# Causal attention on eight cores: real keys and values for the first eight key tiles, token space for the other eight

## The chip, the cores and the metric

The kernel runs on the 8 cores of one Trainium2 chip, as one program with a different first row on each core. The metric is the device time in microseconds (us) of the slowest core, the median of the runs. The engines are TensorE (PE in the rows; PEld is its weight load), VectorE (DVE), ScalarE (ACT), GpSimd (POOL) and SyncE (SP, which only starts transfers). TensorE works at one of two clocks, 1.2 or 2.4 GHz; a row of the profile gives the clock that was granted as a share of the full one.

## The reference

A block of adaptive layer norm, causal attention and a feed-forward part with 4-bit weights. The feed-forward part isn't touched by the change.

```
h = layernorm(x) * (1 + ca) + sa                  # x: 2048 x 512
k, q, v = W_K[i] h, W_Q[i] h, W_V[i] h            # 16 heads i of width 128
scores = q . k, masked where key > query          # 2048 x 2048 per head
attn = softmax(scores / sqrt(128))
z = attn . v
x = x + ga * (W_O z)
h = layernorm(x) * (1 + cb) + sb
x = x + gb * rmsnorm(W_down (silu(W_gate h) * (W_up h)))
```

The six vectors sa, ca, ga, sb, cb, gb come from a product of a conditioning vector with a 512 x 3072 matrix; two of them are needed at the start and four at the end ("mod" jobs).

## The kernel before

**Who does what.** Core c computes query rows c, c+8, c+16, ... : NQ = 256 of the 2048. All cores see the same 16 key tiles of 128 tokens. At key tile k only `live(k)` = 256 - 16k of a core's queries per head can see a key, so tile 0 has 256 queries of a head and tile 15 has 16. Heads are worked in 8 pairs (g = 0 to 7), so a tile's moving operand has 2 live(k) = 512 to 32 columns.

**Precision.** Each operand is held as a high and a low part (f16, or fp32r for weights), and `split_matmul` (L65, L66, L67) makes a product out of three matmuls: high x high, low x high, high x low. "hi" and "lo" in a tile's name are those parts; "hi" is written by ScalarE, "lo" by VectorE as the rest.

**Token space.** No key and no value is ever computed. A query is taken back through the key weights, q' = W_K^T (W_Q h): job "q" (2 parts per pair, one per head), then job "qp" (4 parts per pair) and its copies `qf` (L844), a search for the largest element (`part_range` L1105, jobs "range" and "ranges"), a scale `q_scale` (L1133) and the two halves `qp_hi` (L854) and `qp_lo` (`key_space_lo`, L1141). Scores are then products of q' (512 long: 4 chunks of 128) with the tokens `hT`: 4 x 3 = 12 matmuls of 2 live(k) columns for each key tile. The value sums are taken over tokens too: `value_sums` gives u = sum of prob x token in four banks `ps_u`, 12 matmuls of 2 live(k) columns per tile, with the tokens in rows (`rows16`, turned back from hT on chip, 16 copies at L826). `u_hi`/`u_lo` (L892, L1184) are then multiplied by W_V (job "z", 24 matmuls of 256) and by W_O (job "out", 12 of 512).

**The order of the work.** It is written out by hand. Turn i = 0 to 8 has an S phase and a V phase, each a loop over the 16 key tiles. In S(i) TensorE makes the scores of pair i, ScalarE copies them to SBUF (`copy_scores`, L864), VectorE keeps the maximum (L1153). Between the phases stands a chain: TensorE turns the maxima (job "turn", L614), VectorE reduces (L1157) and builds a diagonal (L1161), TensorE spreads it (job "spread", L620), ScalarE copies it to `top_row` (L871). In V(i) VectorE subtracts `top_row` (`shift`, L1167) tile by tile, ScalarE takes two exponentials (L880, L881), VectorE takes the low part (`prob_lo`, L1173), GpSimd adds up the sums (L1526); TensorE meanwhile makes the value sums of pair i-1. In turn 1 the exponentials of pair 0 stand inside S(1). All other jobs are put behind key tiles by two tables:

```python
S_JOBS = {0: [("q", 0)], 2: [("qp", 0)], 3: [("sums", 0)], 4: [("qp", 1), ("z", 0)], 5: [("z", 1)], ...
V_JOBS = {0: [("turn", 0), ("range", 0)], 1: [("ranges", 0)], 2: [("spread", 0)]}
```

VectorE's share of them is in the tables `S_AFTER` and `V_AFTER`. The jobs write into two PSUM banks (`ps_x`) in turn, and a job waits until the one two before it has been read (`spare_bank`). Scores alternate between two other banks (`ps_s`).

**Weights.** A head's matrix (256 KB) is loaded into one of two raw buffers, and GpSimd splits it (`split_weight`: hi L1507, lo L1509). The last turn (8) makes the value sums of pair 7 beside 22 blocks of feed-forward weights, which are turned on TensorE (L695); then come z and output of pair 7, the second layer norm and the feed-forward part. In the seventh turn stand the second modulations (`second_mods`; the third of them is at L530).

## Time and profile before

| | us |
|---|---|
| median of 3 runs | 686.24 (685.96 to 687.33) |
| the profiled execution, whole | 684.89 |
| its span on the slowest core (core 6) | 682.8 |
| spans of the eight cores | 678.8 to 682.8 |
| TensorE busy | 610.1 (89%) |
| VectorE busy | 452.2 (66%) |
| ScalarE busy | 302.7 (44%) |
| GpSimd busy | 317.2 (46%) |

The span is what the engines' records cover, on the slowest core; the execution is 2.1 us longer. Busy time of TensorE is its matmuls; since they are pipelined, the distance from one start to the next is what one costs. A turn is best cut at the first `shift` behind a copy of `top_row`; the stretches below are cut there.

### The profile page before, as it was taken

The numbers are of one execution on the slowest core, as the hardware profiler recorded it, in microseconds if no ns is written. First come the engines' busy times: TensorE is split into PE (matmuls) and PEld (weight loads), VectorE is DVE, ScalarE is ACT, GpSimd is POOL, SyncE is SP. The second block draws the span as 40 slices with busy tenths as digits, with TensorE's granted clock in tenths as the row PEclk, the third lists the DMA queues.
The fourth block names the chain that finished last, engine by engine and source line by source line (L and its number), as shares of the span: only waits on it lengthen the run. The fifth ranks groups of instructions, "written<-read, shape, count | busy, mean of one in ns | idle before, by whom it ended". The sixth has DMA issues, their size and how long they took to land.

```text
span 682.8 us, 12446 instructions; the slowest of 8 cores (678.8 to 682.8 us)
## 1 busy us (share of the span) xinstructions
PE 610.1 (89%) x4734; PEld 453.5 (66%) x4734; DVE 452.2 (66%) x826; ACT 302.7 (44%) x667; POOL 317.2 (46%) x351
## 2 busy tenths in 40 slices
...
DMA packets 20378, 30.74 MB, mean 45 GB/s; under 512 B 4704, under 2 KB 7264, under 8 KB 20320
## 3 DMA queue, kind: packets, MB, share of 16 engines
...
## 4 chain that ended last, share of the span: by engine, by line
PE 58%; DVE 26%; ACT 7%; issue 5%; DMA 2%; POOL 1%; SPq 1%; DVEq 0%; POOLq 0%; ACTq 0%
DVE prob_lo L1173 7%; DVE score L1167 7%; PE ps_s L65 6%; PE ps_s L66 6%; PE ps_s L67 6%; PE ps_x L65 5%; PE ps_u L65 5%; PE ps_u L67 5%; PE ps_u L66 5%; PE ps_x L66 4%; PE ps_x L67 4%; DVE qp_lo L1141 3%; PE ps_s L695 2%; DMA x_in<-in_x 2%; DVE top L1153 2%
## 5 line engine op out<-in xcount | busy, mean ns | idle before, releaser
L65 PE MATMUL ps_s<-qp_hi,hT_hi 128*128 128x320 f16 (+15 forms) x512 | 137.9, 286 | 14.1 <-ACT score L864 13.1
L66 PE MATMUL ps_s<-qp_lo,hT_hi 128*128 128x320 f16 (+15 forms) x512 | 136.8, 284 | 0.0
L67 PE MATMUL ps_s<-qp_hi,hT_lo 128*128 128x320 f16 (+15 forms) x512 | 136.6, 284 | 0.0
L1526 POOL TENSOR_TENSOR acc<-acc,score 128x480 f32<-128x480 f32 (+14 forms) x120 | 107.5, 896 | 61.3 <-ACT score L881 50.3
L65 PE MATMUL ps_u<-prob_hi,rows 128*128 128x320 f16 (+15 forms) x512 | 132.5, 279 | 0.0
L66 PE MATMUL ps_u<-prob_lo,rows 128*128 128x320 f16 (+15 forms) x512 | 132.0, 279 | 0.0
L1153 DVE TENSOR_TENSOR top<-top,score 128x480 f32<-128x480 f32 (+14 forms) x120 | 66.8, 556 | 98.4 <-ACT score L864 97.6
L67 PE MATMUL ps_u<-prob_hi,rows 128*128 128x320 f16 (+15 forms) x512 | 131.6, 279 | 0.0
L864 ACT ACTIVATE score<-ps_s,q_back 128x512 f32<-128x512 f32 (+15 forms) x128 | 61.7, 486 | 131.5 <-PE ps_s L591 129.8
L1167 DVE TENSOR_TENSOR score<-score,top_row 128x512 f32<-128x512 f32 (+15 forms) x128 | 89.1, 705 | 24.5 <-ACT top_row L871 24.5
L880 ACT ACTIVATE prob_hi<-score 128x512 f16<-128x512 f32 (+15 forms) x128 | 54.7, 427 | 63.3 <-DVE score L1167 62.8
L1173 DVE TENSOR_TENSOR prob_lo<-score,prob_hi 128x512 f16<-128x512 f32 (+15 forms) x128 | 77.9, 612 | 5.9 <-ACT score L881 5.2
L65 PEld LDWEIGHTS ps_s<-qp_hi,hT_hi 128*128 128x128 f16 x512 | 50.3, 100 | 42.1 <-ACT score L864 20.6
L67 PEld LDWEIGHTS ps_s<-qp_hi,hT_lo 128*128 128x128 f16 x512 | 50.1, 99 | 20.0 <-issue 1.9
L67 PEld LDWEIGHTS ps_u<-prob_hi,rows 128*128 128x128 f16 x512 | 49.2, 98 | 18.6
L66 PEld LDWEIGHTS ps_u<-prob_lo,rows 128*128 128x128 f16 x512 | 49.3, 98 | 18.3 <-issue 2.0
L65 PEld LDWEIGHTS ps_u<-prob_hi,rows 128*128 128x128 f16 x512 | 49.5, 98 | 17.6 <-issue 1.4
L66 PEld LDWEIGHTS ps_s<-qp_lo,hT_hi 128*128 128x128 f16 x512 | 50.2, 99 | 15.3 <-issue 1.9
L881 ACT ACTIVATE score<-score 128x512 f32<-128x512 f32 (+15 forms) x128 | 53.3, 416 | 0.0
L1507 POOL TENSOR_SCALAR wo_hi<-w_raw 128x512 fp32r<-128x512 f32 x16 | 11.1, 694 | 59.7 <-PE ps_x L67 58.8
L1507 POOL TENSOR_SCALAR wv_hi<-w_raw 128x512 fp32r<-128x512 f32 x16 | 10.9, 682 | 56.8 <-PE ps_x L67 56.8
L695 PE MATMUL ps_s<-ident,wf 128*128 128x128 f32 x132 | 22.5, 305 | 11.4 <-POOL wf L1539 5.8
...
## 6 DMA issues: line engine op xcount, KB each, us to landing
...
```

The lines of the kernel that those rows point to most:

```text
L65: nc.tensor.matmul(dst, stat[0], mov[0], start=start, stop=False)
L66: nc.tensor.matmul(dst, stat[0], mov[1], start=False, stop=False)
L67: return nc.tensor.matmul(dst, stat[1], mov[0], start=False, stop=stop)
L695: last = nc.tensor.transpose(ps_s[:, w % 2, chunk(c)], wf[:, w % 2, chunk(c)], ident[:, :])
L864: nc.scalar.activation(tile_view(score, k), s_bank(n, k), ACT.Copy, scale=q_back[:, g % 2:g % 2 + 1]).then_inc(s_copied, 1)
L880: nc.scalar.activation(prob[0][:, at], score[:, at], ACT.Exp).then_inc(p_hi, 1)
L881: nc.scalar.activation(score[:, at], score[:, at], ACT.Exp).then_inc(e_ready, 1)
L1153: tt(top[:, :, STEP * k:], top[:, :, STEP * k:], tile_view(score, k), ALU.max).then_inc(top_step, 1)
L1167: tt(tile_view(score, k), tile_view(score, k), top_row[:, :, STEP * k:], ALU.subtract).then_inc(shifted, 1)
L1173: tt(prob[1][:, at], score[:, at], prob[0][:, at], ALU.subtract).then_inc(p_lo, 1)
L1507: nc.gpsimd.tensor_scalar(flat[0], raw[:, n % RAW, :], 1.0, 1.0, ALU.mult, ALU.mult).then_inc(w_hi, 1)
L1526: tt(acc[:, :, STEP * k:], acc[:, :, STEP * k:], tile_view(score, k), ALU.add).then_inc(acc_step, 1)
```

## The change

Two kinds of key tile. For tiles 0 to 7 ("near", NEAR = 8) the kernel now computes keys and values; tiles 8 to 15 ("far") stay in token space, and only for the later 128 queries (NFAR), as no others see them.

- **Job "kk"**, 4 parts per pair (2 heads x 2 halves of 512 tokens), each 12 matmuls of 512 columns with both sides f16: keys W_K h. For this W_K is turned on chip (job "kt", 2 parts of 8 transposes of 128, copied at L953 as 128x1024). Near scores are 6 matmuls of live(k) columns per tile.
- **Job "vv"**, 4 parts per pair, each 24 matmuls of 256: values W_V h for 256 tokens. Near value sums are 6 matmuls of live(k) per tile, straight into the bank of z.
- **Far tiles**: "qp" is now 2 jobs of 12 matmuls of 128 columns, read out straight into its halves; far scores and value sums still take 12 matmuls of 2 live(k) columns (256 to 32). "z" takes 24 matmuls of 128.
- **Scales.** The queries' range search (`part_range`, jobs "range", "ranges") is gone. Weights are instead scaled by a power of two from a bound on their norm: ScalarE squares each pair's Q, K and V matrices (`square`, 128x1024, three per turn), job "norm" sums, and nine tiny VectorE operations (`weight_scales`, `score_scales`, `value_scale`) give the scales. GpSimd now does three operations per pair of heads on 128x1024: scale, hi, lo. At the start a bound on the tokens is found as well (jobs "hb").
- **Weights** are loaded per pair (512 KB) into four raw buffers. **Jobs** rotate over three banks (two `ps_x` and one of `ps_u`). **Pair 0's exponentials** are taken in V(0). Only tiles 8 to 15 are turned back to rows, all in V(0). In the last turn the far tiles come first, and the third modulation stands in V(7).

```diff
+NEAR = 8
+FAR = STEP * NEAR
+NFAR = NQ - FAR
...
-S_JOBS = {0: [("q", 0)], 2: [("qp", 0)], 3: [("sums", 0)], 4: [("qp", 1), ("z", 0)], 5: [("z", 1)], 6: [("z", 2)],
-          7: [("z", 3)], 8: [("q", 1)], 9: [("out", 0)], 10: [("qp", 2)], 11: [("out", 1)], 12: [("qp", 3)], 13: [("out", 2)],
-          14: [("out", 3)]}
...
-V_JOBS = {0: [("turn", 0), ("range", 0)], 1: [("ranges", 0)], 2: [("spread", 0)]}
...
+S_JOBS = {1: [("vv", 0)], 3: [("vv", 1)], 4: [("z", 0)], 5: [("vv", 2)], 6: [("sums", 0)], 7: [("vv", 3)], 9: [("out", 0)],
+          10: [("out", 1)], 11: [("out", 2)], 12: [("out", 3)], 13: [("kt", 0)], 14: [("kt", 1)]}
+S_JOBS_FIRST = {2: [("kk", 2)], 3: [("kk", 3)], 6: [("qp", 0)], 7: [("qp", 1)], 9: [("norm", 0)], 14: [("kt", 0)], 15: [("kt", 1)]}
+V_JOBS = {0: [("turn", 0), ("q", 0)], 2: [("spread", 0)], 3: [("q", 1)], 5: [("kk", 0)], 7: [("kk", 1)], 8: [("norm", 0)], 9: [("kk", 2)],
+          11: [("kk", 3)], 13: [("qp", 0)], 14: [("qp", 1)]}
+V_JOBS_BEFORE_LAST = {0: [("turn", 0)], 2: [("spread", 0)], 5: [("vv", 0)], 7: [("vv", 1)], 9: [("vv", 2), ("mod", 2)], 11: [("vv", 3)]}
...
-RAW = 2
...
+RAW = 4
...
+        def square(m, g):
...
+            nc.scalar.activation(square_junk[:, :], raw[:, n % RAW, :, :].rearrange("p h d -> p (h d)"), ACT.Square,
+                                 accum_out=squares[:, job % 2, at:at + 1]).then_inc(squared, 1)
...
+        def turn_keys_weight(g, part):
+            bank = spare_bank(("kt", g, part)).bitcast(F16)
+            pe.wait_ge(w_split["K"], g + 1)
+            for n in range(PAIR * DC):
+                last = nc.tensor.transpose(bank[:, chunk(n)], w_k[part][:, n // DC, n % DC, :], ident_h[:, :])
+            last.then_inc(kt_turned, 1)
...
+        def own_keys(g, part):
+            half, j = divmod(part, PAIR)
+            bank = spare_bank(("kk", g, part))
+            pe.wait_ge(kt_copied, 2 * (g + 1))
+            for c in range(DC):
...
+                at = slice(half * HALF * P, (half + 1) * HALF * P)
+                last = split_matmul(nc, bank, [w[:, j, c, :] for w in w_t], [part[:, c, at] for part in hT], c == 0, c == DC - 1)
+            last.then_inc(kk_ready, 1)
...
+            if k < NEAR:
+                for j in range(PAIR):
+                    if k % HALF == 0:
+                        pe.wait_ge(kk_lo, 4 * g + PAIR * (k // HALF) + j + 1)
+                    split_matmul(nc, bank[:, j, :], [part[:, k // HALF, j, keys(k % HALF)] for part in kk],
+                                 [q[:, j, STEP * k:] for q in qT], j == 0, False)
...
-            tt(u_slot(1, g, c), ps_u[:, c, :], u_slot(0, g, c).bitcast(F32), ALU.subtract).then_inc(u_lo, 1)
...
+        V_AFTER = {1: [(query_lo, 1, 1)], 6: [(own_keys_lo, 1, 0)], 8: [(scales, 1, None)], 9: [(own_keys_lo, 1, 1)],
+                   12: [(own_keys_lo, 1, 2)], 14: [(own_keys_lo, 1, 3)],
+                   15: [(key_space_lo, 1, 0), (key_space_lo, 1, 1)]}
...
+                pool.wait_ge(w_scale_ready, g + 2 if m == "V" else g + 1)
...
+                nc.gpsimd.tensor_scalar(flat, flat, w_column(g, m), 1.0, ALU.mult, ALU.mult).then_inc(w_scaled, 1)
```

Where the instructions stand now. On VectorE, a usual V phase before, from the shift of tile 4 on (`shift` is L1167, `prob_lo` L1173; `key_space_lo` L1141 is the only other work):

```order
L1167 TENSOR_TENSOR score<-score,top_row 128x384
L1173 TENSOR_TENSOR prob_lo<-score,prob_hi 128x448
L1167 TENSOR_TENSOR score<-score,top_row 128x352
L1173 TENSOR_TENSOR prob_lo<-score,prob_hi 128x416
L1141 SCALAR_TENSOR_TENSOR qp_lo<-qf,q_scale,qp_hi 128x1024 x2
L1167 TENSOR_TENSOR score<-score,top_row 128x320
L1173 TENSOR_TENSOR prob_lo<-score,prob_hi 128x384
```

The end of the same phase now (L1344 is the shift, L1350 prob_lo, L1306 the low half of a key part, L1312 that of the far queries):

```order
L1344 TENSOR_TENSOR score<-score,top_row 128x64
L1350 TENSOR_TENSOR prob_lo<-score,prob_hi 128x128
L1306 SCALAR_TENSOR_TENSOR kk_lo<-ps_u,k_evict,kk_hi 128x512
L1344 TENSOR_TENSOR score<-score,top_row 128x32
L1350 TENSOR_TENSOR prob_lo<-score,prob_hi 128x96
L1350 TENSOR_TENSOR prob_lo<-score,prob_hi 128x64
L1306 SCALAR_TENSOR_TENSOR kk_lo<-ps_x,k_evict,kk_hi 128x512
L1350 TENSOR_TENSOR prob_lo<-score,prob_hi 128x32
L1312 SCALAR_TENSOR_TENSOR qp_lo<-ps_x,k_evict,qp_hi 128x4x128
L1312 SCALAR_TENSOR_TENSOR qp_lo<-ps_u,k_evict,qp_hi 128x4x128
```

Four key parts, nine scale operations and the far queries have come into a phase that held two operations beside its shifts; all read banks that TensorE fills in the same phase.

On ScalarE, the passage from an S phase to a V phase before:

```order
L864 ACTIVATE score<-ps_s,q_back 128x64
L864 ACTIVATE score<-ps_s,q_back 128x32
L871 ACTIVATE top_row<-ps_x 128x512
L880 ACTIVATE prob_hi<-score 128x512
L881 ACTIVATE score<-score 128x512
```

and now (L990 copies scores, L953 the turned key weights, L935 squares, L997 is top_row):

```order
L990 ACTIVATE score<-ps_s,q_back 128x64
L953 ACTIVATE wt_hi<-ps_u 128x1024
L990 ACTIVATE score<-ps_s,q_back 128x32
L953 ACTIVATE wt_lo<-ps_x 128x1024
L935 ACTIVATE square_junk,squares<-w_raw 128x1024 x3
L960 ACTIVATE qT_hi<-ps_u,q_evict 128x256
L997 ACTIVATE top_row<-ps_x 128x512
L1006 ACTIVATE prob_hi<-score 128x512
L1007 ACTIVATE score<-score 128x512
```

The copy of `top_row`, which releases VectorE's first shift, now stands behind three squares and a query's high half.

On GpSimd (POOL), in S(0), behind the last low halves of tokens (L1672 scales, L1674 and L1676 split):

```order
L1699 TENSOR_TENSOR hT_lo<-h_139,hT_hi 128x512 x16
L1672 TENSOR_SCALAR w_raw<-w_raw,w_scale 128x1024
L1674 TENSOR_SCALAR wq_hi<-w_raw 128x1024
L1676 TENSOR_TENSOR wq_lo<-w_raw,wq_hi 128x1024
L1672 TENSOR_SCALAR w_raw<-w_raw,w_scale 128x1024
L1674 TENSOR_SCALAR wk_hi<-w_raw 128x1024
L1676 TENSOR_TENSOR wk_lo<-w_raw,wk_hi 128x1024
```

Before, the same place held `wq_hi`, `wq_lo`, `wk_hi`, `wk_lo` of one head, 128x512 each, and nothing ahead of them needed a scale.

## Rows read from the trace of the kernel before

**Rows 1.** The page: share of an engine, chain that ended last, two costly groups.
```profile
PE 610.1 (89%) x4734; PEld 453.5 (66%) x4734; DVE 452.2 (66%) x826; ACT 302.7 (44%) x667; POOL 317.2 (46%) x351
...
PE 58%; DVE 26%; ACT 7%; issue 5%; DMA 2%; POOL 1%; SPq 1%; DVEq 0%; POOLq 0%; ACTq 0%
...
L1167 DVE TENSOR_TENSOR score<-score,top_row 128x512 f32<-128x512 f32 (+15 forms) x128 | 89.1, 705 | 24.5 <-ACT top_row L871 24.5
...
L1173 DVE TENSOR_TENSOR prob_lo<-score,prob_hi 128x512 f16<-128x512 f32 (+15 forms) x128 | 77.9, 612 | 5.9 <-ACT score L881 5.2
```

**Rows 2.** Windows between first shifts, core 6.
```profile
92.80:140.90 48.10, 42.19 (x339) 29.65 (x336) 33.72 (x61) 27.59 (x63) 26.29 (x30) 0.96 0.11 29
140.90:208.10 67.20, 63.95 (x507) 45.64 (x507) 45.12 (x74) 26.70 (x62) 32.87 (x35) 0.95 0.20 51
...
270.90:337.00 66.10, 62.22 (x502) 44.47 (x500) 46.23 (x77) 26.46 (x62) 32.10 (x32) 0.97 0.13 33
...
404.90:468.40 63.50, 61.00 (x504) 44.26 (x503) 42.44 (x74) 26.86 (x63) 25.95 (x28) 1.00 0.18 55
468.40:549.60 81.20, 75.54 (x532) 52.91 (x530) 47.14 (x83) 24.10 (x56) 25.57 (x26) 0.90 0.16 53
549.60:682.80 133.20, 108.80 (x807) 85.80 (x804) 87.91 (x176) 67.61 (x158) 70.87 (x92) 0.91 0.03 9
```

**Rows 3.** Timeline of TensorE: start, us, operation, idle before and its releaser.
```profile
291.32 0.37 PE L66 MATMUL ps_s<-qp_lo,hT_hi 128*128 128x480 f16 x1
291.52 0.37 PE L67 MATMUL ps_s<-qp_hi,hT_lo 128*128 128x480 f16 x1
...
294.01 0.36 PE L65 MATMUL ps_s<-qp_hi,hT_hi 128*128 128x448 f16 x1 [2.11 <-ACT score L864]
...
562.53 0.22 PE L66 MATMUL ps_u<-prob_lo,rows 128*128 128x128 f16 x1
562.59 0.22 PE L67 MATMUL ps_u<-prob_hi,rows 128*128 128x128 f16 x1
...
622.65 0.28 PE L66 MATMUL ps_x<-u_last_lo,wv_hi 128*128 128x256 f32 x1
622.77 0.28 PE L67 MATMUL ps_x<-u_last_hi,wv_lo 128*128 128x256 f32 x1
```

**Rows 4.** Timeline of VectorE and ScalarE in turn 3's V phase.
```profile
264.21 0.69 DVE L1157 TENSOR_REDUCE most<-ps_x 128x4 f32<-128x512 f32 x1 [1.13 <-PE ps_x L614]
...
267.25 0.15 DVE L1131 TENSOR_SCALAR q_back<-range_a 128x1 f32<-128x1 f32 x1
...
270.92 1.80 DVE L1167 TENSOR_TENSOR score<-score,top_row 128x512 f32<-128x512 f32 x3 [3.31 <-ACT top_row L871]
...
280.13 3.89 DVE L1141 SCALAR_TENSOR_TENSOR qp_lo<-qf,q_scale,qp_hi 128x1024 f16<-128x1024 f32 x2
...
293.29 1.22 ACT L864 ACTIVATE score<-ps_s,q_back 128x512 f32<-128x512 f32 x2
```

**Rows 5.** Single lines of the program: count, then min, median and max in ns.
```profile
L1184 DVE TENSOR_TENSOR u_lo<-ps_u,u_hi x24: 658/680/686, 171.9 to 514.7; 128x512 fp32r<-128x512 f32 x24
...
L1507 POOL TENSOR_SCALAR wq_hi<-w_raw x16: 613/617/1255, 15.4 to 428.0; 128x512 fp32r<-128x512 f32 x16
...
L1509 POOL TENSOR_TENSOR wq_lo<-w_raw,wq_hi x16: 1261/1270/2511, 16.1 to 428.7; 128x512 fp32r<-128x512 f32 x16
...
L1039 ACT ACTIVATE junk<-ps_u x2: 597/597/597, 676.7 to 677.4; 128x512 f32<-128x512 f32 x2
...
L826 ACT ACTIVATE rows<-ps_u x16: 1015/1028/1062, 75.9 to 107.0; 128x1024 f16<-128x1024 f16 x16
```

**Rows 6.** Timeline of GpSimd (POOL) at the start.
```profile
73.15 5.04 POOL L1515 TENSOR_TENSOR hT_lo<-h,hT_hi 128x512 f16<-128x512 f32 x4 [3.21 <-DVE h L1088]
```

**Rows 7.** Timeline of TensorE: the third modulation job in turn 7's S phase.
```profile
525.81 3.71 PE L530 MATMUL ps_x<-c_silu,wm_a 128*128 128x1 f32 x32
529.38 6.43 PE L530 MATMUL ps_x<-c_silu,wm_b 128*128 128x1 f32 x32
```

More of the change, by code:

```diff
@@ L80 @@
-S_JOBS_SECOND = {4: [("q", 0)], 5: [("qp", 0)], 6: [("qp", 1)], 10: [("q", 1)], 11: [("qp", 2)], 12: [("qp", 3)]}
-V_JOBS = {0: [("turn", 0), ("range", 0)], 1: [("ranges", 0)], 2: [("spread", 0)]}
-V_JOBS_FIRST = {0: [("turn", 0)], 2: [("spread", 0)]}
-V_JOBS_SECOND = {0: [("turn", 0), ("range", 0)], 1: [("ranges", 0)], 2: [("spread", 0), ("sums", 0)]}
-def of_turn(i, usual, first, second):
-    return first if i == 0 else second if i == 1 else usual
-MOD_JOBS = {0: [("mod", 0)], 3: [("mod", 1)], 13: [("mod", 2)]}
@@ L135, in x_sequence @@
             for k in range(KT):
-                seq += [j for j in pe_jobs(i, phase, k) if j[0] != "z" or j[2] == 0]
-    seq += [("z", G - 1, 0)] + [("out", G - 1, part) for part in range(PAIR * QT)]
+                seq += [j for j in pe_jobs(i, phase, k) if j[0] != "z"]
+    seq += [("out", G - 1, part) for part in range(PAIR * QT)]
     return seq
@@ L696, in turn_weights @@
             last.then_inc(wf_turned, 1)
-        run = {"q": queries, "qp": key_space, "z": values, "out": output, "mod": second_mods}
-        run_pair = {"turn": turn_maxima, "spread": spread_maxima, "sums": softmax_sums, "range": turn_ranges,
-                    "ranges": spread_ranges}
+        run = {"q": queries, "qp": key_space, "kk": own_keys, "vv": own_values, "kt": turn_keys_weight, "z": values, "out": output,
+               "mod": second_mods, "hb": bound_of_tokens}
+        run_pair = {"turn": turn_maxima, "spread": spread_maxima, "sums": softmax_sums, "norm": weight_norms}
         def do(job):
@@ L744, in _ @@
             turn_weights(w)
-        for c in range(DC):
-            values(G - 1, c)
+        values(G - 1, 0)
         for part in range(PAIR * QT):
@@ L957, in _ @@
         for i in range(G + 1):
-            if i == 1:
-                for k in range(AHEAD):
-                    exponentials(0, k)
             for k in range(KT):
@@ L1135, in key_space_lo, with own_keys_lo @@
[L1135 to L1142 removed]
+        def own_keys_lo(g, part):
+            half, j = divmod(part, PAIR)
+            dve.wait_ge(kk_hi, 4 * g + part + 1)
+            stt(out=k_half(1, j, half), in0=x_bank(("kk", g, part)), scalar=k_evict[:, 0:1], in1=k_half(0, j, half),
+                op0=ALU.mult, op1=ALU.subtract).then_inc(kk_lo, 1)
```

860 lines of the change are left out of this document (495 added, 365 removed).

## The prediction

> **What bounds the kernel now.** I began with the page: TensorE is busy 89% of the span, VectorE 66%, and the chain that ended last lies 58% on TensorE and 26% on VectorE, with `shift` and `prob_lo` as its largest lines [rows 1]. So neither engine alone sets the time; they take turns. The windows show where. In rows 2 the columns are stretch, length, busy time of PE, PEld, DVE, ACT and POOL, granted clock, DMA share and GB/s. Five usual turns, of which the first, the third and the last stand there, take 327.5 us in all (140.9 to 468.4), 65.5 each; TensorE is busy 61 to 64 of it [rows 2]. Turn 7, with the modulations, takes 81.2, the first 48.1, and the rest 133.2.
>
> The timelines show what is hidden in a turn. Turn 3's V phase begins at 264.2 with the reduction of the maxima. The first shift starts at 270.9, 6.7 us later, having waited for `top_row` (idle 3.31), and ScalarE comes to the next scores at 293.3 [rows 4]: from reduction to there 29.1 us, the S phase and its end the other 37. TensorE made two score tiles ahead and then stood for 2.11 us on a copy of ScalarE [rows 3], which stood behind the exponentials, which follow VectorE's shifts. So the S phase is bound by TensorE and the V phase nearly as much by VectorE as by TensorE. That is the question for the change: it takes columns from TensorE and puts VectorE's work into the V phase.
>
> **TensorE, per turn.** Start to start, 480 columns take 0.20 us, 128 columns 0.056 (562.53 to 562.59), and an fp32r matmul of 256 takes 0.12 [rows 3]; that is columns by 2.4 GHz and a few ns. Before: 12 matmuls per tile over 4,352 columns, twice (scores and value sums), 104,448 columns, 43.5 us, and 1 for gaps; q, qp and z 72 x 0.12 = 8.6; out, 12 of twice the width, 2.8; masks, turn, sums 2. In all 57.9.
> After: near tiles hold 1,600 queries of a head, x 6 = 9,600 columns, 4.0 us, twice; far tiles 1,152 x 12 = 13,824 columns, 5.8 us, twice; 1 for gaps; kk 48 x 512 columns 10.4; vv 96 x 256 10.6 (0.11 each); q 2.6; qp and z 24 x 0.056 = 1.35 each; out 2.8; kt 0.9; the rest 2. In all 52.6: the keys and values (21 us) cost nearly what the shorter sums save. TensorE gains 5.3 us a turn. By phase: S has near scores 4.0, vv 10.6, z 1.35, far scores 5.8, out 2.8, kt 0.9, masks, sums and gaps 1.0, together 26.4; V the other 26.
>
> The new jobs have more narrow matmuls: 64 a turn of 128 columns. In turn 3 TensorE's weight loads are busy 44.5 us for 500 of them, 89 ns each [rows 2], yet matmuls of 128 follow each other at 56 ns [rows 3], so loads overlap. I cost them at 0.056. The Trainium skill, "TensorE: Matmul & The Clock Gate", section "Back-to-back issue gap", gives about 81 ns for N=128 in a stream of loads and matmuls and calls 56 ns too low there; by it a turn would have 64 x 25 ns = 1.6 us more, some 11 us in the kernel. The trace's 56 ns in just such a stream decides against it.
>
> **VectorE, the V phase.** I set T to the reduction of the maxima (264.2 before). Until the first shift: ScalarE now has a copy of turned weights (1.03, like the 128x1024 copies of L826), three squares, a query's high half and then `top_row`. A square of 512 columns took 0.597 [rows 5], so one of 1024 about 1.2; together 1.0 + 3.6 + 0.4 = 5.0 from T, as the squares wait for no maximum; TensorE's spread comes earlier than before, as the value sums ahead of it are a quarter of what they were. First shift at T + 5.0 to 5.6, before T + 6.7. So the squares are nearly free, because they take the place of a wait.
> From first shift (270.9) to 293.3 are 22.4 us, with `key_space_lo` 3.9 in it [rows 4]: shifts and low halves take 18.5 (the means on the page, 167 us in 8 pairs, 20.9 busy, bound it from above [rows 1]). New are query_lo 0.34, four kk_lo at 0.68 (like u_lo, the same size out of PSUM [rows 5]) 2.7, nine scale operations at 0.15 [rows 4] and a gap, 1.7, and two qp_lo 1.4; the 3.9 goes. VectorE's phase is 18.5 + 6.1 = 24.6, and 0.3 of waiting at each kk_lo for its high half, 1.2.
> What waits for it: jobs rotate over three banks, so kk part 2 waits until kk_lo 0, at tile 6 in VectorE's order, kk part 3 for kk_lo 1 at tile 9, and the second qp job for kk_lo 2, at tile 12. VectorE is there at about T + 5.3 + 23 = T + 28.5. Behind it stand qp (0.7) and the last value sums, so S begins on TensorE at about T + 31; TensorE's own 26 us of work are hidden in it, with some 5 us idle. Then S 26.4 and 1.3 from last score to reduction: 58.7. After an idle, TensorE starts at 1.2 GHz: turn 3's clock of 0.97 against 1.00 in the last usual turn is 2 us of lost full clock in 66 [rows 2]; with kk half hidden behind VectorE I add 0.6. **A turn takes 59.3**, against 65.5. Bounds: 56.6, if VectorE gets through without waits and TensorE is idle for 4 us only; 62, if squares cost half more, each kk_lo waits 0.8 and the clock takes another 1.
>
> **The start.** GpSimd ends its token halves at 78.2 [rows 6] and the first shift came at 92.8 [rows 2]. Ahead of the tokens' blocks there is now more weight to load and a chain of squares, norm, scales, split, turned weights, keys. I cost this at 4 us, bounded by 0 (all under the tokens' loads) and 8 (all its operations one by one: 1.2 + 1.7 + 5 + 2, less what q took). Then GpSimd splits Q, K and V: each 4 x 0.617 + 2 x 1.27 = 5.0 us [rows 5], from the scales at about 86: 91, 96, 101. kt waits for K (96), and the squares ahead of `top_row` wait for the load of the next V matrix into a buffer that K's split frees, landing near 100; three squares, `top_row` and a table load: first shift at 105, +12.2 (bounds +5 and +17). Before, GpSimd had 3.8 us to do there, and no one waited.
> Turn 1: pair 0's exponentials no longer lie under S(1). V(0) has about 27 us behind its first shift (ScalarE: exponentials 13.5, eight row copies 8.2, high halves), S(1) 22.2 (no z and out), the passage 6.3: 55.5, +7.4.
>
> **The middle.** Five turns of 59.3, and 5.0 for the decoding of 4-bit weights that stands on VectorE in some: 301.5, -26.0. Turn 7: before it was 15.7 over the mean, of which the third modulation on TensorE makes 10.1 [rows 7]; it moves to V(7). So 59.3 + 5.7 = 65.0, -16.2.
>
> **The end.** V(7) to the last instruction was 133.2. Both value sums lose 12 us of TensorE (21.8 to 9.8): -24; z of two pairs -3.0; pair 7's values +10.6 in V(7); the third modulation +10.1 there. Sum -6.3. I take -10.7, as z of pair 7 and its sums, on the path at the end, are shorter for VectorE and ScalarE too (two halves of 0.68 for four of them); bounds -14 and 0.
>
> **Sum.** 12.2 + 7.4 - 26.0 - 16.2 - 10.7 = -33.3; span 682.8 to 649.5; the profiled execution 684.89 to 651.6, and as the median of the runs is 1.35 above that, about **653**.
>
> **Rivals.**
> *TensorE alone is the bound.* If three banks suffice and VectorE's insertions fall into its gaps, a turn is 52.6 and the passage's 2 to 4, 55 to 56.5. For it: VectorE's 46 busy of 66 us in turn 3 [rows 2]. Against: the V phase of VectorE alone. Six turns 3.5 less and the end 2: 630 to 636; 12%.
> *VectorE and ScalarE hold more.* Turn 62 to 63.5, by waits at every bank, restarts at 1.2 GHz, or matmuls of 128 at the longer spacing: 653 + 6 x 3.4 = 673; 21%.
> *Slower.* The decisive mechanism: each kk part is made in a bank that VectorE must free between shifts. If after each wait the 512-column matmuls run at half clock (2.6 us more each, as two are on VectorE's path for their kk_lo), and VectorE's chain stretches likewise, S begins at T + 38. A turn is 66.3, 653 + 6 x 7 + 2 = 697. It decides from 64.8 a turn (33 / 6 = 5.5 more than forecast). For it: a wait of 2.11 already costs clock. Against: ends of parts have slack of two tiles. 10%.
> *Nothing.* The saving of 5.3 on TensorE is returned by VectorE exactly, turn 64.8: 686; 2%.
> My forecast, turn 57.5 to 61, has 55%: alone 642 to 664.
>
> **How the numbers follow.** The range goes to the rivals on both sides, 630 to 679: outside lie the slower case and a little of the first. Faster by over 0.2% (about what a measurement of this kernel can tell) 0.88, within 0.02, slower 0.10.
>
> **What would show it.** First shift of pair 0 near 105, behind a wait for a square on ScalarE. First shifts some 59 apart. In a V phase TensorE idle before kk and qp with kk_lo as releaser; in an S phase hardly idle. TensorE's busy time down by 35 to 45. I am wrong if VectorE's phase behind the first shift isn't 25 to 26 long, if TensorE has less than 2 or more than 8 us idle in a V phase, or if the start loses under 5 or over 17.

## The result and the profile after: slower

The changed kernel takes 705.1 us (median; 703.5 the lowest) beside 686.8 before: a ratio of 1.025, 95% interval 1.023 to 1.028. The forecast was 653. TensorE did lose work, and the time grew. In some executions one die ran at a lower granted clock and took longer: a median here is over all runs of a kernel, a ratio over those without such a die, and e10 and e11 had too few of these for a ratio.

The page after, the same lines as in [rows 1], and the largest new one:

```profile
PE 583.8 (83%) x5179; PEld 464.0 (66%) x5179; DVE 487.8 (69%) x889; ACT 349.2 (50%) x743; POOL 319.7 (45%) x307
...
PE 49%; DVE 27%; ACT 9%; issue 7%; POOL 4%; DMA 2%; SPq 1%; ACTq 0%; DVEq 0%; POOLq 0%
...
L1350 DVE TENSOR_TENSOR prob_lo<-score,prob_hi 128x512 f16<-128x512 f32 (+15 forms) x128 | 81.6, 642 | 33.5 <-ACT score L1007 32.7
...
L73 PE MATMUL ps_x<-hT_hi,wt_hi 128*128 128x512 f16 x88 | 38.2, 434 | 20.3 <-DVE kk_lo L1306 17.3
```

TensorE is busy 26 us less (the forecast had 35 to 45) and its share fell from 89 to 83%. Two idles are new: VectorE stands 33.5 us before `prob_lo` (5.9 in [rows 1]), for ScalarE's exponentials; TensorE stands 17.3 us before key parts in the banks `ps_x`, for VectorE's `kk_lo`, and another 11.6 before those in `ps_u`.

Windows between first shifts of the changed kernel (columns as in [rows 2]):

```profile
0.00:113.90 113.90, 71.29 (x473) 56.84 (x473) 61.12 (x144) 54.02 (x89) 37.70 (x36) 0.88 0.38 110
113.90:173.70 59.80, 49.70 (x454) 37.43 (x455) 44.16 (x77) 37.60 (x78) 27.66 (x25) 0.91 0.10 33
173.70:235.30 61.60, 56.33 (x567) 44.62 (x565) 45.92 (x80) 32.70 (x72) 31.40 (x27) 0.94 0.12 36
235.30:296.90 61.60, 56.34 (x567) 44.66 (x565) 46.00 (x81) 32.70 (x72) 31.40 (x27) 0.94 0.11 35
296.90:363.40 66.50, 58.27 (x566) 45.42 (x564) 52.28 (x83) 32.71 (x72) 33.34 (x27) 0.92 0.10 33
363.40:429.00 65.60, 57.58 (x567) 45.29 (x565) 52.18 (x84) 32.71 (x73) 33.43 (x27) 0.95 0.12 39
429.00:490.60 61.60, 56.34 (x563) 44.49 (x562) 45.92 (x79) 30.61 (x68) 31.40 (x27) 0.94 0.06 19
490.60:563.60 73.00, 63.50 (x556) 46.65 (x554) 51.52 (x89) 27.40 (x64) 23.78 (x23) 0.93 0.22 73
563.60:703.40 139.80, 114.44 (x885) 98.61 (x883) 88.71 (x178) 68.80 (x159) 69.56 (x88) 0.85 0.01 5
```

A turn is numbered here by its S phase: turn 4 is V(3) and S(4). Where the expectations speak of the decoding in "turns 3 and 4", they go by the V phase; these are turns 4 and 5 of the table.

Against the stretches before [rows 2], with the forecast of each term:

| stretch | before | after | change | forecast |
|---|---|---|---|---|
| start to the first shift | 92.8 | 113.9 | +21.1 | +12.2 |
| turn 1 | 48.1 | 59.8 | +11.7 | +7.4 |
| turns 2 to 6 | 327.5 | 316.9 | -10.6 | -26.0 |
| turn 7 | 81.2 | 73.0 | -8.2 | -16.2 |
| the end | 133.2 | 139.8 | +6.6 | -10.7 |
| sum (span) | 682.8 | 703.4 | +20.6 | -33.3 |

**A usual turn.** TensorE in V(2) and S(3), then ScalarE and VectorE (start, us, operation, idle before and releaser):

```profile
250.10 0.61 PE L73 MATMUL ps_u<-hT_hi,wt_hi 128*128 128x512 f16 x1 [4.39 <-DVE kk_lo L1306]
250.50 0.63 PE L74 MATMUL ps_u<-hT_lo,wt_hi 128*128 128x512 f16 x1
...
256.82 0.38 PE L73 MATMUL ps_x<-hT_hi,wt_hi 128*128 128x512 f16 x1
...
260.60 0.22 PE L73 MATMUL ps_x<-qT_hi,wk_hi 128*128 128x128 f16 x1
260.65 0.22 PE L74 MATMUL ps_x<-qT_lo,wk_hi 128*128 128x128 f16 x1
...
262.27 0.23 PE L73 MATMUL ps_u<-qT_hi,wk_hi 128*128 128x128 f16 x1 [0.49 <-DVE kk_lo L1306]
...
263.25 0.27 PE L73 MATMUL ps_s<-qT_hi,kk_hi 128*128 128x256 f16 x1
```

```profile
256.25 0.36 ACT L1006 ACTIVATE prob_hi<-score 128x192 f16<-128x192 f32 x1 [4.20 <-PE ps_u L75]
...
260.35 0.31 ACT L1006 ACTIVATE prob_hi<-score 128x128 f16<-128x128 f32 x1 [2.70 <-PE ps_u L75]
```

```profile
231.01 0.69 DVE L1334 TENSOR_REDUCE most<-ps_x 128x4 f32<-128x512 f32 x1 [0.81 <-PE ps_x L704]
...
249.31 0.74 DVE L1306 SCALAR_TENSOR_TENSOR kk_lo<-ps_u,k_evict,kk_hi 128x512 f16<-128x512 f32 x1
...
254.20 0.74 DVE L1306 SCALAR_TENSOR_TENSOR kk_lo<-ps_x,k_evict,kk_hi 128x512 f16<-128x512 f32 x1
...
256.90 0.36 DVE L1350 TENSOR_TENSOR prob_lo<-score,prob_hi 128x192 f16<-128x192 f32 x1 [1.76 <-ACT score L1007]
...
260.89 0.29 DVE L1350 TENSOR_TENSOR prob_lo<-score,prob_hi 128x128 f16<-128x128 f32 x1 [2.36 <-ACT score L1007]
```

Read in order of time, these rows are a chain that goes round the engines; the expectations call it a ring. Key part 2 waits on TensorE for VectorE's low half of part 0 (249.31), 4.39 us, and then runs at half clock: its matmuls are 0.43 us apart for 512 columns, where those of part 3 are 0.216 apart. Behind it in TensorE's order are the value sums of tiles 10 to 15. `exponentials` writes over the weights of the pair before, so it waits until that tile's value sums are done: ScalarE stands 4.20 and 2.70 us for TensorE. VectorE's next low halves wait for ScalarE (1.76, 2.36), and the low half of key part 2 stands behind them. There the chain comes back to TensorE, whose second job for the far queries waits 0.49 us for that half (262.27). The ring isn't closed: the 4.39 us at its head come from the place of part 0's low half in VectorE's order, behind tile 6, and nothing in these rows delays that half.

**The start.** GpSimd, TensorE and ScalarE around the first maxima:

```profile
79.99 4.70 POOL L1699 TENSOR_TENSOR hT_lo<-h,hT_hi 128x512 f16<-128x512 f32 x4 [1.45 <-DVE h L1219]
...
95.68 1.14 POOL L1672 TENSOR_SCALAR w_raw<-w_raw,w_scale 128x1024 f32<-128x1024 f32 x1 [10.99 <-issue]
...
102.46 2.12 POOL L1676 TENSOR_TENSOR wk_lo<-w_raw,wk_hi 128x1024 f16<-128x1024 f32 x1
```

```profile
104.72 1.01 PE L616 MATMUL ps_x<-ident_h,wk_hi 128*128 128x128 f16 x8 [8.07 <-POOL wk_lo L1676]
```

```profile
87.09 0.47 ACT L990 ACTIVATE score<-ps_s,q_back 128x256 f32<-128x256 f32 x1 [4.47 <-PE ps_s L683]
87.47 1.05 ACT L935 ACTIVATE square_junk<-w_raw 128x1024 bf16<-128x1024 f32 x1
```

The tokens' low halves end at 84.7 (78.2 in [rows 6]); the squares of pair 1 begin only at 87.47, behind the copy of score tile 8, though ScalarE had stood idle for 4.47 us; GpSimd gets the scales at 95.7; TensorE waits 8.07 us for its split of W_K.

**The end.** In V(7) the third modulation stands ahead of the value sums of tile 10:

```profile
578.04 6.08 PE L583 MATMUL ps_u<-c_silu,wm_a 128*128 128x1 f32 x32 [2.47 <-DVE vv_last_lo L1318]
583.97 6.96 PE L583 MATMUL ps_u<-c_silu,wm_b 128*128 128x1 f32 x32
```

```profile
592.98 0.36 ACT L1006 ACTIVATE prob_hi<-score 128x192 f16<-128x192 f32 x1 [13.42 <-PE ps_u L75]
```

```profile
632.17 1.12 PE L792 MATMUL ps_s<-ident,wf 128*128 128x128 f32 x4 [5.04 <-POOL wf L1718]
```

The same chain with a longer job: 12.9 us of TensorE (10.1 in [rows 7]) and 13.4 us in which ScalarE makes no exponential. Later in the stretch TensorE stands 5.04 us for weights that GpSimd splits.

### The profile page after: what moved, and what is told of

Read it like the earlier page. It is cut to its first block, busy times and chain, and to the rows that moved or that the text cites. A ratio compares the mean times of both kernels' runs of the same rounds, so it can differ in the third digit from the quotient of the medians.

```text
span 703.4 us, 13431 instructions; the slowest of 8 cores (698.2 to 703.4 us)
## 1 busy us (share of the span) xinstructions
PE 583.8 (83%) x5179; PEld 464.0 (66%) x5179; DVE 487.8 (69%) x889; ACT 349.2 (50%) x743; POOL 319.7 (45%) x307
## 4 chain that ended last, share of the span: by engine, by line
PE 49%; DVE 27%; ACT 9%; issue 7%; POOL 4%; DMA 2%; SPq 1%; ACTq 0%; DVEq 0%; POOLq 0%
DVE prob_lo L1350 7%; DVE score L1344 7%; PE ps_u L73 5%; PE ps_x L73 5%; PE ps_u L74 5%; PE ps_u L75 5%; PE ps_x L74 5%; PE ps_x L75 5%; PE ps_s L73 3%; PE ps_s L75 3%; PE ps_s L74 3%; ACT square_junk L935 2%; DMA x_in<-in_x 2%; DVE top L1330 2%; PE ps_u L583 2%
## 5 line engine op out<-in xcount | busy, mean ns | idle before, releaser
L990 ACT ACTIVATE score<-ps_s,q_back 128x512 f32<-128x512 f32 (+15 forms) x128 | 62.5, 488 | 138.9 <-PE ps_s L683 138.0
L1006 ACT ACTIVATE prob_hi<-score 128x512 f16<-128x512 f32 (+15 forms) x128 | 54.7, 428 | 113.2 <-PE ps_u L75 63.4
L1350 DVE TENSOR_TENSOR prob_lo<-score,prob_hi 128x512 f16<-128x512 f32 (+15 forms) x128 | 81.6, 642 | 33.5 <-ACT score L1007 32.7
L1344 DVE TENSOR_TENSOR score<-score,top_row 128x512 f32<-128x512 f32 (+15 forms) x128 | 85.7, 679 | 3.6 <-ACT top_row L997 3.6
L73 PE MATMUL ps_x<-hT_hi,wt_hi 128*128 128x512 f16 x88 | 38.2, 434 | 20.3 <-DVE kk_lo L1306 17.3
L73 PE MATMUL ps_s<-qp_hi,hT_hi 128*128 128x256 f16 (+7 forms) x256 | 50.6, 232 | 4.7 <-issue 4.7
L73 PE MATMUL ps_x<-wv_hi,hT_hi 128*128 128x256 f16 x176 | 49.9, 284 | 3.1 <-DVE qp_lo L1312 2.1
L73 PE MATMUL ps_u<-prob_hi,rows 128*128 128x256 f16 (+7 forms) x256 | 50.4, 232 | 0.0
L74 PE MATMUL ps_s<-qp_lo,hT_hi 128*128 128x256 f16 (+7 forms) x256 | 50.4, 231 | 0.0
L75 PE MATMUL ps_s<-qp_hi,hT_lo 128*128 128x256 f16 (+7 forms) x256 | 50.2, 231 | 0.0
L74 PE MATMUL ps_u<-prob_lo,rows 128*128 128x256 f16 (+7 forms) x256 | 50.2, 231 | 0.0
L75 PE MATMUL ps_u<-prob_hi,rows 128*128 128x256 f16 (+7 forms) x256 | 49.8, 231 | 0.0
L74 PE MATMUL ps_x<-wv_lo,hT_hi 128*128 128x256 f16 x176 | 49.8, 283 | 0.0
L75 PE MATMUL ps_x<-wv_hi,hT_lo 128*128 128x256 f16 x176 | 49.7, 283 | 0.0
L74 PE MATMUL ps_x<-hT_lo,wt_hi 128*128 128x512 f16 x88 | 38.1, 433 | 0.0
L1672 POOL TENSOR_SCALAR w_raw<-w_raw,w_scale 128x1024 f32<-128x1024 f32 x22 | 28.7, 1302 | 20.1 <-issue 11.0
L73 PEld LDWEIGHTS ps_s<-qp_hi,hT_hi 128*128 128x128 f16 x256 | 25.2, 101 | 12.7 <-ACT score L990 6.6
```

Of the source, the lines that this page charges most:

```text
L73: nc.tensor.matmul(dst, stat[0], mov[0], start=start, stop=False)
L74: nc.tensor.matmul(dst, stat[0], mov[1], start=False, stop=False)
L75: return nc.tensor.matmul(dst, stat[1], mov[0], start=False, stop=stop)
L990: nc.scalar.activation(tile_view(score, k), s_bank(n, k), ACT.Copy, scale=q_back[:, g % 2:g % 2 + 1]).then_inc(s_copied, 1)
L1006: nc.scalar.activation(prob[0][:, at], score[:, at], ACT.Exp).then_inc(p_hi, 1)
L1344: tt(tile_view(score, k), tile_view(score, k), top_row[:, :, STEP * k:], ALU.subtract).then_inc(shifted, 1)
```

## The experiments

Every kernel is compared with the kernel before on its own chip. The chips differ (686 to 704 us for the kernel before; e5 to e8 ran on the chip with 704, e10 and e11 on one with 698), so the ratios are what to compare, and turns are read from the traces.

| run | edit, on top of | us | ratio to before (95%) |
|---|---|---|---|
| changed kernel | | 705.1 | 1.025 (1.023 to 1.028) |
| e1 | key halves earlier, changed | 660.9 | 0.961 (0.960 to 0.963) |
| e2 | third modulation in the last turn, changed | 693.6 | 1.011 (1.008 to 1.014) |
| e3 | squares and W_K earlier at the start, changed | 695.5 | 1.013 (1.011 to 1.014) |
| e4 | the three together | 641.9 | 0.936 (0.934 to 0.939) |
| e5 | key part 0 alone earlier, changed | 705.4 | 1.011 (1.006 to 1.015) |
| e6 | key jobs later on TensorE, changed | 697.2 | 0.995 (0.989 to 1.001) |
| e7 | decoding in the S phase, e4 | 654.5 | 0.925 (0.915 to 0.936) |
| e8 | squares behind the exponentials, e4 | 658.4 | 0.930 (0.920 to 0.941) |
| e10 | decoding cut into single operations, e4 | 653.3 | no interval given; before 698.4 |
| e11 | e4 again | 654.5 | no interval given; before 698.4 |
| e12 | e10 with the decoding one turn earlier | 631.2 | 0.920 (0.918 to 0.922) |

### e1: the key halves earlier

```diff
-V_AFTER (ScalarE) 6: [(own_keys_hi, 1, 0)], 9: [(own_keys_hi, 1, 1)], 12: [(own_keys_hi, 1, 2)], 14: [(own_keys_hi, 1, 3)]
+V_AFTER (ScalarE) 4: [(own_keys_hi, 1, 0)], 6: [(own_keys_hi, 1, 1)], 10: [(own_keys_hi, 1, 2)], 12: [(own_keys_hi, 1, 3)]
...
-V_AFTER (VectorE) 6: [(own_keys_lo, 1, 0)], 9: [(own_keys_lo, 1, 1)], 12: [(own_keys_lo, 1, 2)], 14: [(own_keys_lo, 1, 3)]
+V_AFTER (VectorE) 4: [(own_keys_lo, 1, 0)], 6: [(own_keys_lo, 1, 1)], 10: [(own_keys_lo, 1, 2)], 12: [(own_keys_lo, 1, 3)]
```

> Edit: in the V phase the high and low halves of the four key parts are taken behind tiles 4, 6, 10 and 12 on ScalarE and VectorE, not behind 6, 9, 12 and 14; nothing else. Theory A (a ring of waits: key part 2 stands on TensorE and waits 4.4 us for the low half of part 0, the value sums of tiles 10 to 15 stand behind it, and ScalarE's exponentials of the next pair wait for these sums): the idle of 4.4 us before key part 2 goes, its matmuls run at the full clock (2.6 us for 4.7), ScalarE's idle of 4.2 and 2.7 us behind value sums goes; a usual turn falls from 61.6 to 57.5 us (56 to 59) and the kernel by 20 to 32 us. Theory B (the amount of VectorE's work sets the V phase, in whatever order): the idle moves elsewhere, a turn stays at 61 to 62, the kernel within 4 us of the changed one.

It gave 44 us, more than theory A's 20 to 32. Windows of turns 1, 2 and 4 (core 7):

```profile
109.10:163.80 54.70, 47.57 (x454) 37.61 (x455) 43.65 (x77) 37.54 (x77) 28.41 (x25) 0.94 0.11 33
163.80:218.80 55.00, 53.77 (x566) 43.95 (x565) 45.97 (x79) 32.70 (x72) 31.03 (x27) 1.00 0.13 40
...
273.80:334.40 60.60, 55.95 (x567) 44.85 (x565) 50.94 (x84) 32.64 (x73) 33.76 (x27) 0.97 0.12 36
```

A usual turn takes 55.0 us for 61.6, with TensorE busy 53.8 of it and the granted clock at 1.00 (full, 2.4 GHz), where it was 0.94. No instruction was removed, so the amount of VectorE's work doesn't set the turn, and theory B is out. Cut where TensorE's first score starts, turn 3 falls into its V and its S phase, first in the changed kernel, then in e1:

```profile
231.01:263.25 32.24, 27.36 (x238) 18.60 (x237) 24.71 (x48) 17.92 (x43) 13.28 (x15) 0.89 0.00 1
263.25:292.54 29.29, 28.91 (x335) 25.98 (x331) 21.23 (x32) 14.78 (x30) 18.12 (x12) 1.00 0.23 74
```

```profile
214.48:240.22 25.74, 24.89 (x238) 18.00 (x237) 22.88 (x45) 17.86 (x43) 12.84 (x13) 1.00 0.01 2
240.22:269.52 29.30, 28.92 (x335) 25.98 (x331) 22.54 (x36) 14.79 (x30) 18.88 (x14) 1.00 0.26 74
```

All 6.5 us lie in the V phase, and TensorE's own time accounts for them: 4.0 us less idle (32.24 - 27.36 against 25.74 - 24.89) and 2.5 less busy time for the same 238 matmuls, as the clock was 1.00 for 0.89. The expectation's own terms (4.4 of idle, 2.1 of clock) make 55.1 of 61.6; its 57.5 did not follow from them. VectorE's waits for ScalarE, 5.3 us in V(2) and 0.4 in e1, run beside TensorE's time and are not a further gain.

### e5 and e6: what in the ring costs

```diff
-V_AFTER (both engines)  6: part 0, 9: part 1, 12: part 2, 14: part 3
+e5, both engines        4: part 0, 9: part 1, 12: part 2, 14: part 3
...
-V_JOBS  8: [("norm", 0)], 9: [("kk", 2)], 11: [("kk", 3)], 13: [("qp", 0)], 14: [("qp", 1)]
+e6      8: [("norm", 0)], 12: [("kk", 2)], 13: [("kk", 3)], 14: [("qp", 0)], 15: [("qp", 1)]
```

> Edit of the changed kernel: only key part 0 has its halves taken earlier (behind tile 4, not 6); parts 1 to 3 stay behind tiles 9, 12, 14. Theory A (ring of waits): key part 2 runs at once, at the full clock, but key part 3 then waits for the low half of part 1 behind tile 9 and the value sums from tile 12 on with it: the turn goes from 61.6 to 58 to 60 us, the kernel to 685 to 697, so a third to two thirds of the 44 us that all four parts gave. Theory B (only the wait before part 2 mattered): nearly all of it, 660 to 668.

> Edit of the changed kernel: on TensorE alone, key parts 2 and 3 stand behind the value sums of tiles 12 and 13 (not 9 and 11), the far queries' two jobs behind 14 and 15; VectorE's and ScalarE's order is as in the changed kernel. Theory A (the loss is that value sums, and so the exponentials, are held behind a job that waits): ScalarE's idle behind value sums goes and a usual turn falls by 2 to 4 us though the key parts are later; kernel 676 to 692. Theory C (TensorE's own idle and half clock are the loss, no matter what stands behind): part 2 starts no earlier, the turn stays within 1 us, 698 to 708.

In e5 usual turns take 61.0 us, less gain than either theory said; turns 2 to 6 together take 316.2 for 316.9. Its ratio of 1.011, against 1.025, is some 10 us of the kernel (theory A: 8 to 20 us). 5.2 of them lie in turn 7, 67.8 for 73.0; the rest was not located. TensorE in V(3) of e5 (core 5):

```profile
307.09 0.39 PE L73 MATMUL ps_x<-hT_hi,wt_hi 128*128 128x512 f16 x1 [0.91 <-DVE kk_lo L1306]
...
315.09 0.39 PE L73 MATMUL ps_x<-hT_hi,wt_hi 128*128 128x512 f16 x1 [3.42 <-DVE kk_lo L1306]
```

The wait went from part 2 to part 3 almost whole (4.4 us to 0.9 and 3.4), because part 1's low half still stood behind tile 9 and behind nine scale operations. It came 22.8 us behind the reduction of the maxima in turn 3 of e5, and 23.2 in the changed kernel. Each late half has to be moved.

e6 leaves VectorE's and ScalarE's order alone and lets the value sums go first. Usual turns take 58.2 us, 3.4 less, as theory A said (2 to 4); turns 4 and 5, with the decoding, lose only some 1.5 and 0.7, and the ratio is 0.995. The V phase of turn 3, its reduction and part 0's low half, TensorE's idles, and the last of ScalarE's behind value sums:

```profile
229.00:257.95 28.95, 25.06 (x238) 18.08 (x237) 24.61 (x48) 18.22 (x46) 12.95 (x15) 1.00 0.01 1
```

```profile
229.00 0.69 DVE L1334 TENSOR_REDUCE most<-ps_x 128x4 f32<-128x512 f32 x1 [0.81 <-PE ps_x L704]
...
247.32 0.74 DVE L1306 SCALAR_TENSOR_TENSOR kk_lo<-ps_u,k_evict,kk_hi 128x512 f16<-128x512 f32 x1
```

```profile
248.11 0.39 PE L73 MATMUL ps_u<-hT_hi,wt_hi 128*128 128x512 f16 x1 [1.92 <-DVE kk_lo L1306]
...
253.36 0.39 PE L73 MATMUL ps_x<-hT_hi,wt_hi 128*128 128x512 f16 x1 [1.97 <-DVE kk_lo L1306]
```

```profile
256.57 0.26 ACT L1006 ACTIVATE prob_hi<-score 128x64 f16<-128x64 f32 x1 [1.43 <-PE ps_u L75]
```

TensorE still waits 3.9 us for the same two halves, but ScalarE waits 1.4 for 6.9. Part 0's low half starts 18.3 us behind the reduction, as in the changed kernel (231.01 to 249.31), and part 2 starts 19.1 behind it in both. So the chain had not made VectorE late at that place, and in this theory C was right. The turn fell even so, which theory C excluded. But TensorE's time again accounts for all of it: of the 3.3 us in this V phase, 2.3 are busy time, as the clock was 1.00 for 0.89 behind two short idles in place of a long one, and 1.0 is idle. How much the chain through ScalarE and VectorE costs by itself, beyond the 0.49 us at its return, is not shown apart from this.

### e2 and e3: the end and the start

```diff
-V_JOBS_BEFORE_LAST ... 9: [("vv", 2), ("mod", 2)]
+V_JOBS_BEFORE_LAST ... 9: [("vv", 2)]
-LAST_V = {3: [("out", 0)], 4: [("out", 1)], 5: [("out", 2)], 6: [("out", 3)]}
+LAST_V = {3: [("out", 0)], 4: [("out", 1)], 5: [("out", 2)], 6: [("out", 3)], 8: [("mod", 2)]}
...
-S phase of turn 0, ScalarE: the squares of ("Q", 1), ("K", 1), ("V", 0) ahead of the table's jobs at k == 8
+S phase of turn 0, ScalarE: the same squares behind the table's jobs at k == 7
-S_JOBS_FIRST ... 9: [("norm", 0)]      S_AFTER_FIRST (VectorE) ... 10: [(scales, 0, None)]
+S_JOBS_FIRST ... 8: [("norm", 0)]      S_AFTER_FIRST (VectorE) ... 8: [(scales, 0, None)]
-        return ([("Q", i + 1), ("K", i + 1)] if i + 1 < G else []) + ([("V", i)] if i < G else [])
+        return ([("K", i + 1), ("Q", i + 1)] if i + 1 < G else []) + ([("V", i)] if i < G else [])
```

> Edit: the third modulation (64 matmuls of one column) is made in the last turn behind its ninth tile, not in the V phase of pair 7 behind tile 9. Theory A (in that V phase it stands ahead of value sums for which ScalarE's exponentials wait, so its 12.9 us and the 2.5 us before them are all on the path; in the last turn half of it lies under a wait for the weights of the output): the idle of 13.4 us on ScalarE goes, kernel 7 us faster (5 to 10). Theory B (it only costs its own time on TensorE, wherever it stands): within 2 us of the changed kernel.

> Edit: at the start the squares of pair 1's weights are taken behind score tile 7, in an idle stretch of ScalarE, not behind tile 8; their sum and the scales two tiles earlier; GpSimd splits K before Q. Theory A (the first shift waits for a chain squares, norm, scales, three splits of 4.4 us on GpSimd, turned key weights, the next load and its squares): the first shift moves from 114.0 to about 106 (104 to 109), the kernel by 6 to 9 us. Theory B (the start is bound by the tokens, loaded later behind 512 KB weights): the first shift stays within 2 us.

e2 (its edit also moves VectorE's operations on that job, `second_columns`, into the last turn) gave 11.5 us, above the 5 to 10 of theory A. The job starts at 610.8 there and lasts 10.9 for 12.9, with no wait for GpSimd behind it, and ScalarE's idle at the exponential of 192 columns is 0.41 for 13.42. TensorE's idles of 0.2 us and more in the stretch sum to 13.5 us (core 0) for 19.6, and its granted clock is 0.88 for 0.85: the job now lies where TensorE had stood, 5.04 us of it for GpSimd. e3 gave 9.6 us; the copy of the maxima that precedes the first shift came at 104.8 for 113.3. In both the rival is out. How much of e3 is due to the squares and their scales and how much to W_K's turn was not separated.

### e4 and e11: the three together

> Edit: the three edits together (key halves earlier, third modulation in the last turn, squares and split of K earlier at the start). Theory A: the gains add up, since they lie in different stretches: 33 to 48 us off the changed kernel, 659 to 672 us, faster than the kernel before. Theory B: within 6 us of the changed kernel, slower than before.

641.9 us: 63 us below the changed kernel, and a ratio of 0.936 to the kernel before. The gains of e1 to e3 are 65.3 in sum: they lie in different places and nearly add up. This exceeds what theory A had said, mostly by e1's surplus.

> The version with the three edits once more, unchanged, beside its next edit on the same chip. Its ratio to the kernel before should be 0.936 again (0.930 to 0.942).

There is no ratio on this chip, so the expected 0.936 is neither borne out nor refuted by it. The trace has the same turns as e4 (55.0, 55.0, 60.6, 60.4, 54.7).

### e8: the squares are free where they are

```diff
-V_JOBS = {0: [("turn", 0), ("q", 0)], 2: [("spread", 0)], 3: [("q", 1)], ...
+V_JOBS = {0: [("turn", 0)], 1: [("spread", 0)], 2: [("q", 0)], 3: [("q", 1)], ...
-V phase, ScalarE: squares ahead of the copy of the maxima
+V phase, ScalarE: squares behind the exponentials of tile 2
```

> Edit of the version with the three edits: the three squares stand behind the third exponential, not ahead of the copy of the maxima; the spread of the maxima goes ahead of the first query job on TensorE. If the squares cost nothing where they are (the copy starts 0.3 us behind the spread, and TensorE is busy 53.8 of 55.0 us): the first shift of a turn comes 1 to 1.5 us earlier but the turn gains at most 0.8, kernel 636 to 642. If they were on the path: 2 us a turn, 628.

Usual turns take 55.6 to 55.7 us, against 55.0: no gain, 0.6 lost. The kernel's ratio can't be told from that of e4. The first shift comes 3.3 us behind the reduction, for 4.3, so it did come earlier, and the turn had no use for it. The edit moves two things: with the query's job no longer ahead of it, TensorE now stands 0.99 us before the spread, for VectorE's diagonal. The forecast's claim that the squares are nearly free holds.

### e7, e10, e12: the decoding of the 4-bit weights

Turns 4 and 5 are 60.6 and 60.4 us in e4. Their V phases have three or four decoding operations on VectorE ahead of the last halves, and in turn 4 TensorE waits 2.75 us for one of these (`qp_lo`).

```diff
-V phase, k == KT - 2:                decode_codes(i)
+e7,  next S phase, k == 7:           decode_codes(i - 1)
+e10, S phases, one operation at a time: (4, 10), (4, 12), (4, 14), (5, 10), (5, 12), (5, 14), then six in turn 7's
+e12, S phases, one operation at a time: (3, 10), (3, 12), (3, 14), (4, 10), (4, 12), (4, 14), then six in turn 7's
```

> Edit of the version with the three edits: the decoding of 4-bit weights (4 to 5 us of VectorE in three turns, behind tile 14 of V phases) stands behind tile 7 of the next S phase. If VectorE's slack in the S phase (5.2 us idle behind score copies in a usual turn) hides it: turns 3 and 4 go from 60.5 to 56 us and turn 7 by 3, kernel 9 to 12 us faster, 630 to 633. If it is only moved: within 2 us of 641.9.

> Edit of the version with the three edits: the decoding of 4-bit weights is cut into single operations, one behind the additions of the output at tiles 10, 12 and 14 of the S phases of turns 4 and 5, the last six in turn 7's S phase. If VectorE's idle behind score copies there (0.4 to 1.8 us at a time) hides single operations, where it could not hide four in a row that held a value bank for 3.8 us: turns 3 and 4 (60.6 and 60.4) fall to 55 to 57, with at most 1 us more in turn 5, kernel 6 to 12 us below the version with the three edits on the same chip. If not: within 2 us of it.

> Edit of the version whose decoding is cut into single operations: the six operations for the first weights stand one turn earlier, in the S phases of turns 3 and 4. In that version turn 4 took 62.3 us since a square waited 7.2 us for its weights: the queue of transfers stood at the load of the second coded weights, which waits for the sixth decoding operation. If that is the cause, the wait of 7 us goes and all of turns 2 to 6 take 55 to 56 us; the kernel comes 6 to 8 us below that version: span 627 to 633. If not, turn 4 or 5 keeps some 62 us.

e7 missed: turns 4 and 5 took 61.7 and 61.5. Its ratio, 0.925, has an interval that overlaps e4's, on another chip. TensorE in S(4) waited for a value bank that VectorE reads behind the decoding:

```profile
317.54 0.79 PE L73 MATMUL ps_x<-wo_hi,z_hi 128*128 128x512 f32 x1 [3.83 <-DVE vv_lo L1320]
```

e10 cut it up. Turn 4 fell to 55.7, but turn 5 rose to 62.3, with ScalarE waiting for weights (core 4). Cores 0 to 3 have a median span of 634.6 us for 639.7 in e11, 5 us less, under the 6 to 12 expected:

```profile
382.73 1.06 ACT L937 ACTIVATE square_junk<-w_raw 128x1024 bf16<-128x1024 f32 x1 [7.18 <-DMA w_raw<-in_w_all]
```

In the program of SyncE, the load of the second coded weights waits for the sixth decoding operation, and the next pair's weights are behind it. e12 has these six one turn earlier and nothing else. Windows of turns 3, 4, 5 and 7 of e12 (core 0):

```profile
217.30:273.00 55.70, 53.49 (x564) 43.70 (x562) 48.46 (x84) 32.73 (x72) 31.76 (x27) 1.00 0.12 39
273.00:328.80 55.80, 53.85 (x566) 44.00 (x565) 48.38 (x83) 32.73 (x72) 31.52 (x27) 1.00 0.12 39
328.80:383.80 55.00, 54.08 (x569) 44.21 (x567) 45.40 (x79) 32.62 (x72) 31.74 (x27) 1.00 0.15 46
...
438.50:501.40 62.90, 60.32 (x555) 45.70 (x554) 48.77 (x89) 27.35 (x63) 22.55 (x23) 0.97 0.25 85
```

All of turns 2 to 6 take 54.7 to 55.8, as expected, so the wait of 7 us was the queue's, and the kernel takes 631.2 us: a ratio of 0.920, the best version here, 8% under the kernel before.

## Why the prediction was wrong

The forecast missed by 53.9 us of span: the end 17.3, turns 2 to 6 15.4, the start 8.9, turn 7 8.0, turn 1 4.3.

**Wrong step: "TensorE's own 26 us of work are hidden in it, with some 5 us idle".** The wait itself was foreseen, at its place and with its size (4.4 us, for `kk_lo` behind tile 6). I took VectorE's chain as the length of the V phase and TensorE's idle as slack beside it. But all of TensorE's remaining work stands behind that idle and has to be done before the scores begin: the V phase is TensorE's 24.9 us of work, 4.9 of idle, and 2.5 for the lower clock behind it, together 32.2. The term for the clock was 0.6. With the halves moved (e1) TensorE needs 25.7, though VectorE has the same work. The working had the last value sums behind the waiting jobs, but not who waits for them in turn: ScalarE's exponentials, then VectorE, which waits 5.3 us in this phase where 1.2 were counted. Turn 1 and turn 7 have the same waits, and there they explain the miss.

That 32.2 came near the forecast 31 is luck. VectorE's phase behind the first shift was 30.5 us (235.33 to 265.87) and not 25.8; its work was near the cost, 25.2 for 24.6, and the rest its waits. The first shift came at T + 4.3 for T + 5.3, and the scores do not wait for VectorE's last halves: they begin 2.6 us before these end.

**The S phase, 29.3 where 27.7 was forecast.** The larger part of the miss in a usual turn (61.6 for 59.3) is here, 8 us in five turns, and e1 and e6 leave it as it is. TensorE is busy 28.9 of it. From the last score to the reduction it is 1.9 us for 1.3; the other microsecond is in work that was counted as 26.4.

**Near: TensorE's price list.** 52.6 us per turn were counted; with almost no waits it is busy 53.8, and the difference is in the S phase. By the Trainium skill, "TensorE: Matmul & The Clock Gate", section "Back-to-back issue gap", matmuls of 128 columns would come about 81 ns apart; the trace doesn't agree: 260.60 to 260.65 and on at 56 ns, as in [rows 3].

**The decoding, 5.0 for 8.9.** Turns 4 and 5 are 4.9 and 4.0 us longer than their neighbours.

**The start, +12.2 for +21.1.** The mis-sized term is the time of the scales: "about 86", 95.7 in the trace. The tokens' part was 6.5 for 4. The larger part is order: squares behind a score copy that waits for late tokens; e3, which moves them and W_K's turn, took back 9.6. The splits were shorter than costed (4.4 us for 5.0).

**Turn 1, +7.4 for +11.7.** TensorE waits for `kk_lo` here too: e1 takes the turn from 59.8 to 54.7 (up to 55.8 by the core), where 55.5 was forecast.

**Turn 7, -16.2 for -8.2.** The forecast was 65.0 and the turn took 73.0. TensorE waits 4.1 us for `kk_lo` in V(6), and e1, which moves only the halves, takes the turn to 64.3; so the miss of 8.0 is the failed step again. What is left of the turn over a usual one, 9.3 us in e1, holds the modulations, the last decoding, and four operations on the second gate, behind tile 14 on VectorE, which hold the last maximum: TensorE stands 2.05 us for it.

**The end, -10.7 for +6.6.** "The third modulation +10.1 there" was priced as TensorE's own time with nothing behind it; with its restart at half clock it was 12.9, and ScalarE made no exponential for 13.4. e2 took back 11.5. Of the forecast, 4.4 us (-10.7 for a sum of -6.3) had no row behind them. TensorE's busy time in the stretch rose from 108.8 to 114.4, at a clock of 0.85 for 0.91 [rows 2], where the sum had it fall. The rest was not traced to single rows and stays open.

**The rivals.** "VectorE and ScalarE hold more" had the usual turn at 62 to 63.5, by waits at every bank and restarts at 1.2 GHz; at 61.6, and 65.6 to 66.5 with the decoding, it was the nearest for the turns. The slower one had the mechanism nearly (keys made in banks that VectorE must free between shifts, then half clock: 2.6 us, measured 2.5, for one part of the two), but its point of decision, 64.8 us a turn, was not reached: the kernel is slower at 61.6 a turn, because the start, turn 1, turn 7 and the end came out 38.5 us above the forecast, where I had let the usual turns alone decide. "TensorE alone is the bound", 55 to 56.5 a turn, is what e1 made true. That e12 came out at 631, in its 630 to 636, is partly chance: e12 has the decoding out of the way, which that rival had not assumed.
